# Placing the split activations after the small tensors in on-chip memory

## What was changed

The two split activation tensors are allocated after the small tensors instead of ahead of them. All tensors that come later stay where they are. By the declared sizes the small tensors take 808 bytes in each partition before rounding, about 960 if each is rounded up to 32 bytes; xr, AH, AL, gbuf, wraw, WH and WL are whole multiples of 2 KB. So AH and AL began at a multiple of 2 KB and now begin off one by the size of the small tensors, as WH and WL do before and after.

```diff
         xr = sb("xr", [P, TILES, D])
-        AH = sb("AH", [P, KT, TOK], F32R)
-        AL = sb("AL", [P, KT, TOK], F32R)
         ident = sb("ident", [P, P])
         sumsq = sb("sumsq", [P, 2, TILES])
         rstd = sb("rstd", [P, 2, TILES])
...
         oth = sb("oth", [P, 2, 3])
         asum = sb("asum", [P, 3])
         sb("line_fill", [P, 8])
+        AH = sb("AH", [P, KT, TOK], F32R)
+        AL = sb("AL", [P, KT, TOK], F32R)
         gbuf = sb("gbuf", [P, 2, SEQ])
```

## The program it belongs to

```python
h   = res + mamba2(rmsnorm(x, ln1_w), w_in, conv_w, ..., w_out)
h2  = rmsnorm(h, ln2_w)
mlp = silu(h2 @ gate_w.T) * (h2 @ up_w.T) @ down_w.T
x   = layernorm(x + h + mlp)
# octonion block: Wq is the weight rounded to {-s, 0, +s}
M   = einsum('jik,jod->koid', S_OCT, Wq)
out = layernorm(x + down(silu(gate(x)) * up(x)))    # each einsum('...id,koid->...ko', xp, M)
```

## The kernel as it stood

| what | value |
|---|---|
| time, median of 3 runs | 507.75 us (506.97 to 507.91) |
| profiled execution: its own time, its span | 508.72 us, 506.9 us |
| TensorE matmul busy, share of the span | 491.9 us, 97% |
| TensorE weight load busy | 393.2 us, 78% |
| VectorE, ScalarE, GpSimd busy | 222.2, 156.2, 181.8 us |
| chain that ended last | PE 82%, DVE 6%, issue 4%, POOL 3%, ACT 2%, DMA 1% |
| 200 to 300 us: PE busy, granted clock | 100.00 us, 1.00 |
| 400 to 450 us: PE busy, granted clock | 50.00 us, 1.00 |

### Its profile

One profiled execution on the slowest core, in us unless ns is written; L12 is line 12 of the kernel. 1 busy time (PEld: TensorE's weight loads), 2 busy tenths in 40 slices (PEclk: granted clock), 3 DMA queues, 4 the chain that ended last, 5 costly groups with the idle time before them and its releaser, 6 DMA issues.

```text
span 506.9 us, 6048 instructions
## 1 busy us (share of the span) xinstructions
PE 491.9 (97%) x2229; PEld 393.2 (78%) x2229; DVE 222.2 (44%) x356; ACT 156.2 (31%) x251; POOL 181.8 (36%) x178
## 2 busy tenths in 40 slices
PE   7999999999899999999999999999999999999995
PEld 6978767666578888888888888788788888888884
DVE  4787996799861111111111163222776221222453
ACT  6558555332322121211212152222213433332000
POOL 5424799679641121303112031111223343333010
PEclk9989999999999999999999999999999999999999
DMA  8320242000005523224152324330000000000111
GB/s 300 120 84 1 83 154 101 1 0 1 1 0 147 153 69 102 72 73 116 40 157 64 94 72 128 95 87 8 1 1 0 1 0 1 0 1 1 62 43 62
DMA packets 32470, 31.63 MB, mean 62 GB/s; under 512 B 15552, under 2 KB 25792, under 8 KB 32448
## 3 DMA queue, kind: packets, MB, share of 16 engines
q1 hardware_dynamic: 32448, 31.34, 20.0%
HBM read 27.06 MB, written 4.26 MB: 62 GB/s over the span
## 4 chain that ended last, share of the span: by engine, by line
PE 82%; DVE 6%; issue 4%; POOL 3%; ACT 2%; DMA 1%; SPq 0%; POOLq 0%; DVEq 0%; ACTq 0%
PE ps L769 18%; PE ps L770 18%; PE ps L771 18%; PE ps L1043 8%; PE ps L1044 8%; PE ps L1075 3%; PE ps L1073 3%; DVE xn L1089 1%; POOL RH L421 1%; DVE yg L1243 1%; PE ps L777 1%; DMA xr<-x_rows 1%; POOL RL L423 1%; DVE AL L1316 1%; DVE S L1230 1%
## 5 line engine op out<-in xcount | busy, mean ns | idle before, releaser
L769 PE MATMUL ps<-AH,WH 128*128 128x512 f32 (+1 forms) x320 | 123.9, 387 | 1.1 <-DVE AL L297 1.1
L770 PE MATMUL ps<-AL,WH 128*128 128x512 f32 (+1 forms) x320 | 123.1, 385 | 0.0
L771 PE MATMUL ps<-AH,WL 128*128 128x512 f32 (+1 forms) x320 | 121.5, 380 | 0.0
L513 POOL TENSOR_TENSOR WL<-wraw,WH 128x1024 fp32r<-128x1024 f32 x18 | 43.2, 2403 | 153.5 <-ACT WH L688 119.3
L1288 DVE TENSOR_TENSOR hraw<-gbuf,ps 128x512 f32 (+1 forms) x28 | 19.2, 687 | 122.5 <-PE ps L771 122.5
L769 PEld LDWEIGHTS ps<-AH,WH 128*128 128x128 f32 x320 | 60.4, 189 | 15.1 <-issue 2.0
L771 PEld LDWEIGHTS ps<-AH,WL 128*128 128x128 f32 x320 | 60.5, 189 | 12.2
L1043 PE MATMUL ps<-AH,GU 128*128 128x512 f32 (+1 forms) x184 | 69.8, 384 | 0.0
L1044 PE MATMUL ps<-AL,GU 128*128 128x512 f32 (+1 forms) x184 | 69.4, 381 | 0.0
L770 PEld LDWEIGHTS ps<-AL,WH 128*128 128x128 f32 x320 | 60.6, 189 | 11.1 <-issue 0.2
L522 POOL TENSOR_TENSOR FL<-gbuf,FH 128x512 fp32r<-128x512 f32 x22 | 28.4, 1292 | 50.6 <-ACT FH L750 50.6
(11 more groups left out here) (148 smaller groups left out, 688.7 us busy)
## 6 DMA issues: line engine op xcount, KB each, us to landing
wraw<-w_stream SPq DMA_DIRECT2D x25, 512.0 KB, 3.6
GU<-gu_table SPq DMA_DIRECT2D x64, 88.0 KB, 3.2
out<-xr SPq DMA_DIRECT2D x8, 256.0 KB, 2.0
xr<-x_rows SPq DMA_DIRECT2D x3, 512.0 KB, 6.6
oraw<-oct_raw SPq DMA_DIRECT2D x1, 1056.0 KB, 9.7
wraw<-w_out SPq DMA_DIRECT2D x2, 512.0 KB, 3.4
DN<-dn_table SPq DMA_DIRECT2D x32, 32.0 KB, 1.9
gu_table<-tpos SPq DMA_DIRECT2D x2, 352.0 KB, 4.1
```

The lines of the kernel that those rows point to most:

```text
L513: pool.tensor_tensor(WL[:, slot, :], wraw[:, slot, :], f(WH[:, slot, :]), ALU.subtract).then_inc(w_lo, 1)
L769: pe.matmul(out_ap, sH, mH, start=start, stop=False)
L770: pe.matmul(out_ap, sH, mL, start=False, stop=False)
L771: return pe.matmul(out_ap, sL, mH, start=False, stop=stop)
```

## Measured

The kernel now needs 0.68% less time.

| | before | after |
|---|---|---|
| time, median | 507.83 us (8 runs) | 505.06 us (503.42 to 506.38, 8 runs) |
| ratio after to before | | 0.9932, 95% interval 0.9913 to 0.9951 |
| profiled execution: own time, span | 508.72 us, 506.9 us | 505.32 us, 503.3 us |

What follows compares the result with a forecast made beforehand. TensorE, 82% of the chain of waits, was taken to bound the kernel wherever the change acts. Gains of 2.6 and 2.2 us made 4.8 of 507.75, so 503.0; the forecast was 503.8 us, range 501.8 to 510.0.

Steps and rivals of the forecast that it cites:

- The spacing of TensorE's matmuls sets the time wherever the change acts, and nothing else changes.: Whole kernel, hardly pausing from 140 us: matmul spacing counts, only AH and AL move, no instruction or wait is removed.
- Equal offsets bring the pace of the last product everywhere.: Products with AH or AL: from 229.0 or 233.3 ns per matmul to about 226.8, as with FH and DN.
- The offsets have to be equal within 2 KB.: Products with AH or AL: offsets were compared by place in a 2 KB frame; one common offset brings the quick spacing.
- The sum: Products with AH or AL: gains of 2.6 and 2.2 us, together 4.8 us of 507.75, so 503.0 us.
- The 2.2 us for down: Down stage, AH or AL stationary: 336 matmuls gain 6.5 ns each, 2.2 us.
- The other term: Products with AH or AL moving: 864 matmuls plus 336 of the table product gain 2.2 ns each, 2.6 us.
- Rival: only the stationary operand's offset counts, 506.3 us.: Down stage alone gains 336 x 4.3 ns, 1.4 us, if 229 ns results; no chance of its own, faster overall 0.55.
- Rival: a moving operand that starts off the 2 KB frame costs 4.3 ns, 512.9 us.: Products with AH or AL moving: 1,200 matmuls pay 4.3 ns each, 5.2 us; chance of slower 0.23.
- Rival: the spacing hangs on something else, and nothing moves.: All stages: bank order or block shape sets the spacing, so no change; chance of within 0.2% 0.22.
- The doubt behind it: Down stage: the tile index shifts the stationary offset by 512 bytes without spacing swings, favouring no effect or a weak one.

## Looking back

### Why the prediction was right, and where its sum was off

The main cause is shown. A matmul of 512 columns follows the one before it after 226.6 ns when its moving and its stationary operand begin at the same offset modulo 256 bytes in their partition, and after 229 to 233 ns when they do not. Before the change the split activations (AH, AL) and the weights beside them differed by 960 bytes, 64 short of a multiple of 256: 229.0 ns in gate and up, where the activations move, and 233.3 ns in down, where they are stationary. After it both stages run at 226.6 ns. Leaving the activations where they were and putting 64 bytes of filler ahead of the weights, which makes the difference 1024, gave the same: 226.5 ns and 504.16 us.

- **The spacing of TensorE's matmuls sets the time wherever the change acts, and nothing else changes.** Right from the first gate matmul on. Instructions are the same in number, and the span shrank by 3.6 us, 3.4 us of it in gate and up (158.19 to 156.71 us) and down (80.66 to 78.70 us). Not right ahead of it, in the input projection, as said below.
- **Equal offsets bring the pace of the last product everywhere.** Right: that product had its two operands at one offset already and ran at 226.8 ns, and in long runs the others now run at 226.5 to 226.8. The prediction had one equal pair against two unequal ones, and argued from that alone; the runs then confirmed it.
- **The offsets have to be equal within 2 KB.** This was stricter than needed. Differences of 256 and 1024 bytes gave 504.93 and 504.16 us, as quick as the change.
- **The sum: 4.8 us, so 503.0 us, moved to 503.8, towards a rival's 506.3.** Too large, though the range held the result: the time is 505.06 us, and 3.5 us came by the ratio, 3.6 by the profiled spans. The 2.2 us for down measured 1.96. The other term is the one mis-sized: 1,200 matmuls at 2.2 ns were to give 2.6 us, and gate, up and the table product gave 1.48 + 0.37 = 1.85. Gate and up alone came out as summed (672 x 2.2 ns = 1.48 us). Two things are missing in the rest.
  - It counted the 192 full matmuls of the input projection, 0.4 us. Their pace did fall, 229.8 to 228.0 ns, but TensorE does not set the time there. The first gate matmul came 0.20 us later than before, and over the eight kernels it came at 138.4 to 140.5 us in no order by the offsets. In the chain of waits from 60 to 80 us GpSimd has 57% (first rows below).
  - It took the table product for one long run. Behind a pause or a group of transposes the first ten matmuls take 228 to 232 ns each even with equal offsets (second rows: 9 steps in 2.09 us, 232 ns). Before the change they took 228 to 230 ns in the table product, so there nothing is gained. The mean of the table product's steps under 0.3 us went from 228.9 to 227.2 ns, not to 226.6. And the 32 matmuls of 256 columns at its head became slower, 3.60 to 3.79 us from the first start to the last (third rows). The term had 336 x 2.2 ns = 0.74 us for this stage; it gave 0.37, and these 32 are 0.19 us of the shortfall.
- **Rival: only the stationary operand's offset counts, 506.3 us.** Wrong. Gate and up, where the stationary operand did not move, went from 229.0 to 226.6 ns.
- **Rival: a moving operand that starts off the 2 KB frame costs 4.3 ns, 512.9 us.** Wrong: with everything moved up together by another 64 bytes the kernel took 504.96 us. That the last product was quick for its short pieces is wrong too: gate, up and down reach its pace without them.
- **Rival: the spacing hangs on something else, and nothing moves.** Wrong: two stages quickened by moving two tensors. The doubt behind it was that in down the stationary offset shifts by 512 bytes from tile to tile and the spacing does not swing. This evidence could not tell, as 512 is a multiple of the 256 bytes in which the pattern repeats, so every tile of the stage has the same difference.

The chain of waits of the kernel after from 60 to 80 us, by line (RH and RL are made by GpSimd):

```profile
by line: POOL RH L421 35.0%; POOL RL L423 22.0%; issue 21.1%; PE ps L867 4.9%; PE ps L769 4.5%; PE ps L771 3.4%; PE ps L770 3.4%; PE ps L871 2.4%; PE ps L870 2.3%; PE ps L868 2.3%; POOLq L420 0.2%
```

The kernel after in down, behind a group of transposes; from 372.74 to 374.83 are 9 steps:

```profile
372.07 0.60 PE L777 MATMUL ps<-ident,xr 128*128 128x128 f32 x4
372.43 0.48 PE L769 MATMUL ps<-WH,AH 128*128 128x512 f32 x1
372.74 0.40 PE L770 MATMUL ps<-WL,AH 128*128 128x512 f32 x1
...
374.83 0.39 PE L770 MATMUL ps<-WL,AH 128*128 128x512 f32 x1
```

The last of the 32 matmuls of 256 columns, in the kernel before and in the kernel after (the first started at 378.88 and at 375.64 us):

```profile
382.48 0.28 PE L1044 MATMUL ps<-AL,GU 128*128 128x256 f32 x1
...
379.43 0.28 PE L1044 MATMUL ps<-AL,GU 128*128 128x256 f32 x1
```

What stays open is the step inside the chip. The weight load for the next matmul is shown beside the running matmul, so the two reads meeting in the memory is a natural reading, but it was only argued: no run took the weight loads away, and the sign of the cost (64 above agreement costs 6.7 ns, 64 below 2.4) has no explanation here. Nor has the cost of having one of the two activation tensors out of line.

### What to carry to other kernels

Where TensorE runs without a break, take the distance from start to start in each stage. If stages with the same columns and the same clock differ by one or a few per cent, compare the byte offsets of the moving and the stationary operand modulo 256, from the addresses in the built program. A filler of 64 bytes may be the whole repair, and all operands of a product must be brought in line: with one of the two activation tensors left behind the kernel took 509.99 us, more than with neither moved (507.71 in the same series). Count the gain only where TensorE sets the pace, and only for long runs of matmuls. Only fp32r matmuls of 512 columns were shown to gain; the few of 256 columns lost.

### What the runs showed of the hardware that was not expected

- Spacing of fp32r matmuls of 512 columns, at the full granted clock, by the difference of the offsets (stationary less moving, modulo 256): 0: 226.6 ns; 64: 233.3; 128: 232.4; 192: 229.0. Differences of 256 and 1024 bytes are as 0, 960 is as 192. Differences between these four were not tried, nor other types.
- Mixed offsets can cost more than common ones: with AL alone out of line (by 192), gate and up took 232.1 ns per matmul, where AH and AL both out of line by as much took 229.0. In down it was the other way, 231.0 against 233.3.
- After transposes or a wait the first ten matmuls of 512 columns took 228 to 232 ns each even with equal offsets, in all four kernels that have them; in the middle of a long run it was 226.5 to 226.8.
- With 256 columns the order is another: from the first to the last start of the 32 matmuls at the head of the table product it was 3.60 us at a difference of 192 (the kernel before), 3.73 at 64, 3.76 at 128, and 3.78 to 3.79 at 0. The best difference at 512 columns is the worst here. This is one short group in each trace, and no run was made for it.
- The Trainium skill, page "SBUF — State Buffer", section "Who interferes with whom", gives TensorE two independent read ports for the moving operand and the weight load and says that it never waits on anyone. Its subject is one engine beside another. Inside TensorE the same instructions took 226.6 to 233.3 ns apart, by nothing but the place of their operands, so two ports by themselves did not make the spacing independent of the addresses; whether the two reads wait for each other no run here shows.
- The Trainium skill, page "TensorE: Matmul & The Clock Gate", section "Wait — 56ns, not 53.3ns?", gives 215.7 ns from start to start for 512 columns back to back at the full clock. No stretch read here reached it; the best is 226.5 ns, with a weight load before each matmul.
